# One 1 MB transfer per attention unit in place of two of 512 KB

**Trace summary.** How to read it: one execution, slowest core, us unless ns; L and a number is a source line. 1 busy time by engine, 2 the same in 40 slices (tenths; PEclk the granted TensorE clock), 3 DMA queues, 4 the chain that set the end, 5 groups by cost and what they waited for, 6 DMA issues and landing times.

```text
span 1004.0 us, 19634 instructions
## 1 busy us (share of the span) xinstructions
PE 974.0 (97%) x6680; PEld 735.0 (73%) x6746; DVE 840.3 (84%) x1984; ACT 748.7 (75%) x1234; POOL 690.3 (69%) x365
## 2 busy tenths in 40 slices
PE   8999999999899999999999999999999899999998
PEld 6879988999665566565665656666565699999898
DVE  6699999997969999999999999999999665555653
ACT  7754575546689999999999999999999544444444
POOL 2666766765167988989999899898988734444210
PEclk9999999999999999999999999999999999999999
DMA  8748879879999999999999999999998422221001
GB/s 276 275 132 284 261 256 315 299 250 325 374 302 403 405 388 387 402 403 369 387 364 365 366 361 392 377 353 365 346 354 263 138 86 78 71 69 42 22 23 42
DMA packets 141412, 275.26 MB, mean 274 GB/s; under 512 B 19954, under 2 KB 76018, under 8 KB 141186
## 3 DMA queue, kind: packets, MB, share of 16 engines
q1 hardware_dynamic: 140882, 273.93, 77.1%
q10 hardware_dynamic: 432, 0.07, 0.0%
HBM read 222.03 MB, written 51.92 MB: 273 GB/s over the span
## 4 chain that ended last, share of the span: by engine, by line
PE 62%; ACT 29%; DVE 5%; issue 2%; DMA 1%; POOL 0%; SPq 0%; DVEq 0%; ACTq 0%; POOLq 0%
PE psH L619 17%; ACT t_bt L957 16%; PE psO L619 16%; PE psT L735 11%; ACT t_pt L847 8%; PE psS L724 5%; PE psV L748 5%; PE psQ L619 4%; PE psA L619 2%; PE psS L722 1%; ACT t_mb L979 1%; ACT t_cv L847 1%; DVE t_y L1105 1%; ACT t_chf L1022 1%; ACT t_cTh L847 1%
## 5 line engine op out<-in xcount | busy, mean ns | idle before, releaser
L1508 POOL TENSOR_TENSOR t_bt<-t_bt,t_mb 128x1024 f32<-128x1024 f32 x198 | 418.6, 2151 | 44.6 <-DMA t_bt<-in_fside_Bx16xSxS 44.6
L1289 DVE CUSTOM_DVE_ANT_0 t_bt<-psS,t_bt 128x512 f32<-128x512 f32 x512 | 337.7, 686 | 26.4 <-PE psS L724 24.0
L957 ACT ACTIVATE t_bt<-t_bt,t_nm 128x512 f32<-128x512 f32 x512 | 347.3, 725 | 4.5 <-DVE t_nm L1289 4.5
L735 PE MATMUL psT<-t_idf,t_bt 128*128 128x128 f32 x2048 | 309.2, 274 | 8.4 <-ACT t_bt L957 6.9
L735 PEld LDWEIGHTS psT<-t_idf,t_bt 128*128 128x128 f32 x2048 | 249.6, 141 | 69.4 <-ACT t_bt L957 20.6
L724 PE MATMUL psS<-t_ks,t_qs 128*128 128x512 bf16 x466 | 177.2, 380 | 2.8 <-issue 2.5
L847 ACT ACTIVATE t_pt<-psT 128x512 f32<-128x512 f32 x268 | 160.5, 599 | 21.5 <-PE psT L735 21.0
L1299 DVE COPY t_pt<-psT 128x512 f32<-128x512 f32 x244 | 167.4, 686 | 2.6 <-PE psT L735 2.6
L748 PE MATMUL psV<-t_pt,t_vs 128*17 128x512 f32 x1024 | 134.1, 598 | 0.0
L724 PEld LDWEIGHTS psS<-t_ks,t_qs 128*128 128x128 bf16 x512 | 49.9, 97 | 85.3 <-DVE t_nm L1289 83.4
L884 ACT ACTIVATE psH<-psH,t_bi 128x512 f32<-128x512 f32 x64 | 42.3, 662 | 71.5 <-PE psH L619 68.4
(11 more groups left out here) (185 smaller groups left out, 1943.2 us busy)
## 6 DMA issues: line engine op xcount, KB each, us to landing
t_bt<-in_fside_Bx16xSxS SPq DMA_DIRECT2D x256, 512.0 KB, 7.4
sc_qk<-t_parts SPq DMA_DIRECT2D x64, 384.0 KB, 6.3
t_qs<-sc_qk SPq DMA_DIRECT2D x64, 256.0 KB, 6.2
t_ks<-sc_qk SPq DMA_DIRECT2D x64, 256.0 KB, 7.3
t_wo_f<-in_L_cond_Wo SPq DMA_DIRECT2D x8, 1024.0 KB, 6.5
sc_qk<-t_parts SPq DMA_DIRECT2D x32, 256.0 KB, 8.3
t_wi_f<-in_L_cond_Wi SPq DMA_DIRECT2D x7, 1024.0 KB, 8.7
sc_v<-t_v SPq DMA_DIRECT2D x8, 544.0 KB, 7.9
```

The lines of the kernel that those rows point to most:

```text
L735: ins = e.transpose(psT[turned_bank(n)][:, kk, :], bt[u % NB][:, t, kk * 128:(kk + 1) * 128], idf[:, :])
L957: e.activation(p, p, ACT.Exp, bias=nm[:, n % NR:n % NR + 1], scale=-1.0).then_inc(a_exp, 1)
L1289: e.tensor_tensor_reduce(bt[u % NB][:, t, :], s, bt[u % NB][:, t, :], -1.0, 3.0e38, ALU.add, ALU.min, nm[:, n % NR:n % NR + 1]).then_inc(v ...
L1508: e.tensor_tensor(bt[u % NB][:, hs, :], bt[u % NB][:, hs, :], mb[b % 2][:, hs, :], ALU.add).then_inc(g_M, 1)
```

**Old kernel.**

- time, median of 3 runs: 1005.61 us (1004.97 to 1007.13)
- the profiled execution: 1005.74 us, its span 1004.0 us
- busy over the span: TensorE 97%, VectorE 84%, ScalarE 75%, GpSimd 69%
- granted TensorE clock: 1.00
- moved by DMA: 275.26 MB, mean 274 GB/s
- bias transfers: 256 of 512 KB, median 7.4 us from issue to landing

**Computes.**

```python
scores = jnp.einsum('bhqd,bhkd->bhqk', q / math.sqrt(HEAD_DIM), k)
scores = scores + attention_bias          # (8, 16, 512, 512) float32
scores = jnp.where(src_mask, -jnp.inf, scores.astype(jnp.float32))
probs = jax.nn.softmax(scores, axis=-1).astype(v.dtype)
ctx = jnp.einsum('bhqk,bhkd->bhqd', probs, v)
```

**Modification.** The two halves of a unit's bias are joined into one transfer with one semaphore. Its wait is for the fourth transpose of the old unit; before, the first half waited for the second and the second half for the fourth. VectorE and GpSimd wait for the joined semaphore. GpSimd's additions stay in halves.

```diff
-        d_b = [[sem(f"d_b{i}{h}") for h in range(2)] for i in range(NB)]
+        d_b = [sem(f"d_b{i}") for i in range(NB)]
...
-            def load_bias(u, h):
-
-                hs = slice(2 * h, 2 * h + 2)
+            def load_bias(u):
+
                 if u >= NB:
-                    P.wait_ge(p_T, 4 * (u - NB) + 2 * h + 2)
-                load(d_b[u % NB][h], bt[u % NB][:, hs, :], bias[u // H, u % H][:, hs, :])
+                    P.wait_ge(p_T, 4 * (u - NB) + 4)
+                load(d_b[u % NB], bt[u % NB][:, :, :], bias[u // H, u % H])
...
-                while nextb < 2 * UNITS and n >= 2 * nextb - 4 * NB + 1 + LAG + 1:
-                    load_bias(nextb // 2, nextb % 2)
+                while nextb < UNITS and n >= 4 * nextb - 4 * NB + 3 + LAG + 1:
+                    load_bias(nextb)
                     nextb += 1
...
             for u in range(2, NB):
-                load_bias(u, 0)
-                load_bias(u, 1)
-            nextb, at = 2 * NB, 0
+                load_bias(u)
+            nextb, at = NB, 0
...
                 P.wait_ge(p_sc, n + 1)
-                P.wait_ge(d_b[u % NB][t // 2], 16 * (u // NB + 1))
+                P.wait_ge(d_b[u % NB], 16 * (u // NB + 1))
...
                     hs = slice(2 * i, 2 * i + 2)
-                    P.wait_ge(d_b[u % NB][i], 16 * (u // NB + 1))
+                    P.wait_ge(d_b[u % NB], 16 * (u // NB + 1))
```

More of the change, by code:

```diff
@@ L426, in first_attention_loads @@
                 P.wait_ge(g_wil, B + 1)
-                load_bias(0, 0)
-                load_bias(0, 1)
+                load_bias(0)
                 P.wait_ge(g_wol, B + 1)
-                load_bias(1, 0)
-                load_bias(1, 1)
+                load_bias(1)
                 P.wait_ge(p_hid, NM * B)
```

**Effect.** Slower: a run takes 0.60% more time than it did.

The changed kernel takes 1011.82 us (median of 6 runs, 1009.23 to 1012.92) against 1005.45 us for the kernel before (6 runs). The ratio is 1.0060, 95% interval 1.0046 to 1.0074. The profiled execution took 1011.65 us with a span of 1009.9 us, against 1005.74 us and 1004.0 us.

A forecast was written before the change was run, and what follows sets the result against it. The prediction took the attention tile loop as the bound, with TensorE, VectorE and ScalarE nearly full. Against 1005 us if slack suffices, GpSimd's used-up slack would cost 4 to 6 us: 1009.5 us, range 1004 to 1022.

The forecast's parts named there:

- A landing of 7.5 us and 2.0 us of delay leave 2.1 us of slack.: First half of a unit's bias buffer: freed 2.0 us later, landing 7.5 us, addition 2.15, spare time falls from 4.0 to 2.1.
- The last byte of the joined transfer lands about as late as the old second half.: Bias loads in the attention loop: joining was expected to leave the last landing about unchanged, since queues are full either way.
- The 1.3 us that the prediction feared: Bias landing: if the whole megabyte lands 1.3 us later, nearly every run stalls about 1 us, time near 1027 us.
- 24 runs of five units, of which a third to a half cost 0.5 us each, 4 to 6 us in all.: Attention loop: GpSimd falls behind over 24 five-unit runs; VectorE waits in a third to half, 0.5 us each, 4 to 6 total.
- Half as many issues and semaphore waits give nothing back.: Bias issue on SyncE: halving issues and semaphore waits was claimed to gain nothing, since SyncE has spare time.

**Why the prediction was right, and where a term was off.**

The forecast was 1009.5 us, slower, in a range of 1004 to 1022; it came to 1011.82 us, 0.6% slower (interval 0.46 to 0.74%). The direction and the mechanism held. The sum was too small, its count of stalls and its price of one were both wrong and partly made up for each other, and one statement about the transfer was wrong.

- **Main cause.** The kernel is slower because VectorE now has to wait for GpSimd. In the kernel before, GpSimd adds the mask to 13 of 16 units, 4.3 us for a unit that lasts 3.9 us. It can do that only because it is ahead of VectorE when a run of such units begins. Its lead is the time from the end of its addition to a unit's first half until VectorE starts on that unit. The change makes the first half of each unit's bias usable 2.2 us later (median, counted from VectorE's last work on the unit that held the buffer before), and the lead shrinks from a median of 3.64 us to 1.12 us. VectorE then waits for GpSimd 12 times, 5.7 us in all between 300 and 750 us, where before it never did. The proof is the kernel in which GpSimd's addition was cut from 2.15 to 1.65 us: with the same late transfers it took 1006.41 us, ratio 1.0002 to the kernel before (interval 0.9993 to 1.0012), and the unchanged transfers with the same cut gave 1.0002 too.

- **"A landing of 7.5 us and 2.0 us of delay leave 2.1 us of slack."** This held roughly: 4.0 us before the change and 2.1 us after it were forecast for a GpSimd with no backlog, and the leads worked out from the traces, which contain the backlog, have medians of 3.64 and 1.12 us. They fell by 2.5 us where 2.0 were forecast.

- **"The last byte of the joined transfer lands about as late as the old second half."** The median from issue to landing was 8.0 us against 7.5 over all halves. The 0.5 us look small beside the landing, but they come out of a slack of 2.1 us. The 1.3 us that the prediction feared did not come. The Trainium skill ("DMA: Bandwidth & Descriptors", Rules for kernel authors) asks for 128 partitions and at least 1 MiB per DMA for the most bandwidth, which would speak for the joined transfer. Here it brought no bandwidth, since the DMA engines were full already (share 1.00 and 1.01 from 300 to 750 us): the kernel before moved 378 GB/s from 300 to 750 us, the changed one 374 GB/s.

- **24 runs of five units, of which a third to a half cost 0.5 us each, 4 to 6 us in all.** This term was mis-sized in its count and in its price. Of the 24 runs of units whose mask GpSimd adds, only 7 have five units; 15 have four and 2 have two. From 300 to 750 us VectorE's 12 waits for GpSimd lie in five runs, not in 8 to 12. But a stall can cost far more than 0.5 us: in the profiled execution the attention loop lost 4.46 us, nearly all of it at three places, 3.0 us near 400 us, 0.9 near 467 us and 0.4 near 665 us. Each is a run of five, each had a transfer that took long to land (10.3, 9.4 and 8.6 us), and in each GpSimd also had to split a weight, that is to compute its low part (1.3 us), in the middle of the run. Two more runs of five hold such a split, and after them the delay did not stay. In the runs of four the split comes after the additions to the last unit, and GpSimd has none to make for the unit behind it. None of these runs cost anything that lasted. So the prediction named the right ingredients, late landings and weight splits, but priced every stall alike, and that its total came within 2.4 us of the measured loss of 6.4 is in part luck.

- **What the sum left out.** The loop accounts for 4.46 us of a span that is 5.9 us longer. The rest lies behind the loop, where the granted clock of that execution was 0.50 from 798.2 to 801.4 us. Such spells came without the change too, and were worth about 1.6 us: of 23 further executions of the kernel before, the 11 with a mean clock of 1.000 took 1005.29 us (median) and the 12 with a slightly lower one 1006.90.

- **Late issue or joined signal.** The prediction's sum had only the late issue as a delay. With two transfers of 512 KB, the late issue alone made the kernel 0.21% slower, and the joined signal alone, with every transfer issued as early as before, 0.24%. Both together made it 0.97% slower, more than twice the 0.45% of the two. The delays themselves nearly add up: the median lead fell from 3.64 us to 1.89 with the first, to 1.56 with the second and to 0.60 with both. A kernel that still has some lead loses little; once it is gone in many places (41 of 97 units start without any, against 13 and 20), late landings are passed on: VectorE waited for GpSimd 19 times and 6.9 us with both, 9 times and 2.4 us, and 6 times and 2.6 us, with one each. That is how the numbers are read here; no run took the lead away step by step. The Trainium skill, in the same section of "DMA: Bandwidth & Descriptors", advises to issue a DMA early and wait on its semaphore late. The run with the late issue alone agrees with the first half of that, by its 0.21%; no run here moved a wait to a later place.

- **"Half as many issues and semaphore waits give nothing back."** This step failed. Late, joined and in two transfers the kernel was 0.97% slower (interval 0.82 to 1.12), late and joined in one transfer 0.60% (0.46 to 0.74), each against the kernel before and not side by side. So the single transfer gave back roughly 0.4% of the time that delay and joining cost. The traces show a difference that goes the same way: the whole unit had landed 8.3 us after the first issue with two transfers and 8.0 us with one (medians over the stage), and the second of two issues came 0.38 us behind the first. Whether the missing issue or the longer rows did it was not separated.

**What to carry to other kernels.**

Before two transfers are joined, ask when the first consumer needs the first bytes and when the first part of the buffer falls free: a joined transfer is asked for later and can be used later, here by 2.2 us for the first half of a unit that lasts 3.9. Judge it by the lead of the slowest helper engine, and not by whether the critical engine waits now. A helper that needs more time per unit than the pipeline gives it (4.3 against 3.9 us here) lives on its lead, and its lead is the number to work out. Work it out for the worst run, not for the mean: the loss came where five such units, a late landing and one more job of 1.3 us met. When two small delays draw on the same lead, their costs need not add up: here 0.21% and 0.24% became 0.97%.

**What the runs showed of the hardware that was not expected.**

With the DMA queues full (share 0.96 to 1.04 of the 16 engines in windows of 50 us from 300 to 750 us), one transfer of 1 MB landed within about the time of one of 512 KB: medians 8.0 and 7.5 us from issue over the attention stage, so time to landing there is mostly not the transfer's own bytes: at the 374 GB/s of the stage 1 MB would take 2.8 us, an estimate. Of two transfers of 512 KB issued 0.38 us apart the first landed 6.1 us after its issue and the second 7.9 us after its own.

Just behind the attention loop the granted TensorE clock of the changed kernel fell for a short spell. It was 0.72 of 2.4 GHz on average from 796 to 802 us, and 0.50, which is 1.2 GHz, from 798.2 to 801.4 us. In the window ahead of it TensorE had been busy 4.62 of 6 us:

```profile
790.00:796.00 6.00, 4.62 (x40) 3.14 (x32) 5.83 (x12) 0.60 (x1) 4.25 (x4) 1.00 0.93 262
796.00:802.00 6.00, 4.88 (x18) 3.94 (x19) 2.86 (x6) 1.90 (x4) 5.92 (x3) 0.72 0.29 69
```

What made the clock fall is not shown: in the kernel before TensorE was busy only 3.50 of the 6 us from 790 to 796 us, and the clock stayed at 1.00. The spell is not the cause of the result: three of the six executions of the changed kernel had a mean clock of 1.000, and took 1009.23, 1011.48 and 1012.77 us.
